# The large weight loads of the later layers moved in nine pieces between the rows of maxima of heads 10 to 14

### What is the reference?

```python
def reference(x, ctx, mask, ...):              # x (2, 512, 128), ctx (2, 32, 96), all float32
    x = x + attn(_layernorm(x), Wq, Wk, Wv, Wo)          # 16 heads of 64, 4 key heads, rope, alibi
    x = x + xattn(_layernorm(x), ctx, mask, ...)         # 8 heads of 64 over 32 context rows
    x = x + ffn(_layernorm(x), ln1, w_qkv, w_proj, ln2, gate, w1, w2)
    return x

def ffn(x, ...):
    x = x + msa(layernorm(x), w_qkv, w_proj)             # 16 heads of 8
    x = x + moe(layernorm(x), gate, w1, w2)
    return x

def moe(x, gate_w, gate_b, w1, w2):            # w1 (8, 128, 512), w2 (8, 512, 128)
    one_hot = one_hot(argmax(x @ gate_w + gate_b), 8)
    h = gelu(einsum('td,edh->teh', x, w1))
    return einsum('te,ted->td', one_hot, einsum('teh,ehd->ted', h, w2))
```

### Which lines change?

The loads behind the plan are taken out. In heads 10 to 14, at the entries `("st", v, 0)` and `("st", v, 2)`, SyncE issues `wm`, then `w1s` in four pieces of two experts, then `w2s` in four pieces of one hidden tile, 0.5 MB each. The waits on `e_w1` and `e_w2` count four pieces.

```diff
+WEIGHTS_AT = (10, 11, 12, 13, 14)
...
                 elif e[0] == "m" and e[1] >= ROWS_PE:
                     maximum_row(e[1])
+                elif e[0] == "st" and e[2] in (0, 2) and e[1] in WEIGHTS_AT:
+                    n = 2 * WEIGHTS_AT.index(e[1]) + e[2] // 2
+                    if n == 9:
+                        continue
+                    if n == 0:
+                        sp.wait_ge(p_done, 2)
+                        sp.dma_start(wm, w_msa).then_inc(s_later, 16)
+                    elif n < 5:
+                        sp.wait_ge(a_wlo, 2)
+                        some = slice(2 * n - 2, 2 * n)
+                        sp.dma_start(w1s[:, some], w1.rearrange("e d h -> d e h")[:, some]).then_inc(e_w1, 16)
+                    else:
+                        for s in range(2):
+                            sp.wait_ge(a_qaux[s], 32)
+                        sp.dma_start(w2s[:, n - 5], w2[:, n - 5]).then_inc(e_w2, 16)
...
-            sp.wait_ge(a_whi, 2)
-            sp.wait_ge(a_wlo, 2)
-            for c in range(2):
-                half = slice(c * E // 2, (c + 1) * E // 2)
-                sp.dma_start(w1s[:, half], w1.rearrange("e d h -> d e h")[:, half]).then_inc(e_w1, 16)
-            sp.wait_ge(a_qaux[0], 32)
-            sp.wait_ge(a_qaux[1], 32)
-            sp.dma_start(w2s[:], w2).then_inc(e_w2, 16)
-            sp.wait_ge(p_done, 2)
-            sp.dma_start(wm, w_msa).then_inc(s_later, 16)
...
-            pe.wait_ge(e_w1, 32)
+            pe.wait_ge(e_w1, 64)
...
-            act.wait_ge(e_w2, 16)
+            act.wait_ge(e_w2, 64)
```

### What does the profiler show before the change?

How to read it: one execution, slowest core, us unless ns; L and a number is a source line. 1 busy time by engine, 2 the same in 40 slices (tenths; PEclk the granted TensorE clock), 3 DMA queues, 4 the chain that set the end, 5 groups by cost and what they waited for, 6 DMA issues and landing times. The chain is left out here.

```text
span 212.8 us, 3379 instructions; the slowest of 8 cores (205.2 to 212.8 us)
## 1 busy us (share of the span) xinstructions
PE 192.8 (91%) x1233; PEld 127.5 (60%) x1233; DVE 150.0 (70%) x272; ACT 108.6 (51%) x193; POOL 104.5 (49%) x86
## 2 busy tenths in 40 slices
PE   8489989999999899999999999927998899987994
PEld 8367767645466445564564554815995544466994
DVE  1468859887899979899989786625867886126324
ACT  2358896778875676655345443071223376750020
POOL 7233566579468875857875746066012890001000
PEclk9758999999999999999999999995799999999999
DMA  5983264651006431504200079800000000000000
GB/s 110 230 217 73 53 148 100 154 129 25 0 5 146 100 70 26 125 5 106 65 1 1 1 224 346 313 11 3 0 0 3 0 0 3 0 3 0 0 5 12
DMA packets 10349, 14.97 MB, mean 70 GB/s; under 512 B 4091, under 2 KB 5243, under 8 KB 10172
## 3 DMA queue, kind: packets, MB, share of 16 engines
q1 hardware_dynamic: 10332, 14.75, 27.9%
HBM read 8.36 MB, written 0.07 MB: 40 GB/s over the span
## 5 line engine op out<-in xcount | busy, mean ns | idle before, releaser
L1204 ACT ACTIVATE probs<-bank 128x512 f32<-128x512 f32 x64 | 37.5, 600 | 28.4 <-PE bank L565 27.7
L1319 POOL TENSOR_TENSOR psums<-psums,probs 128x512 f32<-128x512 f32 x32 | 44.9, 1405 | 8.9 <-ACT probs L1204 7.0
L924 DVE TENSOR_REDUCE mneg<-bank 128x1 fp32r<-128x512 f32 x64 | 42.0, 672 | 10.2 <-PE bank L533 9.6
L533 PE MATMUL bank<-khaux,qaux 96*128 96x512 f32 x64 | 29.1, 463 | 2.4 <-DVE mneg L924 1.0
L572 PE MATMUL bank<-probs,vst 128*64 128x512 f32 x128 | 30.8, 604 | 0.0
L564 PE MATMUL bank<-qaux,khaux 97*128 97x512 f32 x64 | 28.6, 446 | 0.5 <-ACT probs L1204 0.5
L626 PE MATMUL bank<-onesb 128*128 128x128 bf16 x360 | 26.6, 234 | 1.2 <-DVE onesb L834 1.1
L1319 POOL TENSOR_TENSOR psums<-probs 128x512 f32<-128x512 f32 x16 | 20.4, 1276 | 12.1 <-ACT probs L1204 12.1
L626 PEld LDWEIGHTS bank<-onesb 128*128 128x128 bf16 x360 | 24.1, 107 | 3.4 <-DVE onesb L834 1.1
L565 PE MATMUL bank<-qfull,klohi 128*128 128x512 f32 x64 | 25.5, 399 | 0.0
L533 PEld LDWEIGHTS bank<-khaux,qaux 96*128 96x128 f32 x64 | 19.6, 309 | 9.8 <-DVE mneg L924 5.6
(11 more groups left out here) (194 smaller groups left out, 311.8 us busy)
## 6 DMA issues: line engine op xcount, KB each, us to landing
qfull<-qhi SPq DMA_DIRECT2D x16, 128.0 KB, 2.4
qfull<-qlo SPq DMA_DIRECT2D x16, 128.0 KB, 2.4
warena<-in_w SPq DMA_DIRECT2D x2, 1024.0 KB, 10.0
w2s<-in_w SPq DMA_DIRECT2D x1, 2048.0 KB, 18.2
qaux<-qhi SPq DMA_DIRECT2D x15, 128.0 KB, 2.3
cossin<-in_cos_sin SPq DMA_DIRECT2D x1, 512.0 KB, 7.3
warena<-in_rest_w SPq DMA_DIRECT2D x1, 512.0 KB, 9.4
prepw<-in_prep_w SPq DMA_DIRECT2D x1, 512.0 KB, 11.2
```

The lines of the kernel that those rows point to most:

```text
L533: nc.tensor.matmul(MAXB[t % 2][:], qaux[0:MROW, u].rearrange("k (q t) -> k t q", t=QT)[:, t], khaux[0:MROW, g], start=True, stop=True).the ...
L924: nc.vector.tensor_reduce(mneg[:, n % 2, t:t + 1], MAXB[t % 2][:], AX.X, ALU.max, negate=True).then_inc(a_mx, 1)
L1204: nc.scalar.activation(probs[:, n % 4, t], STB[t % 2][:], ACT.Exp, scale=HD ** -0.5).then_inc(a_exp, 1)
L1319: ins = nc.gpsimd.tensor_tensor(sums, probs[:, n % 4, 0] if t == 1 else sums, probs[:, n % 4, t], ALU.add)
```

### How long did it take before?

| | |
|---|---|
| time, median of 3 runs (lowest to highest) | 214.82 us (214.15 to 215.7) |
| profiled execution: its own time | 214.62 us |
| its span, slowest core (core 7) | 212.8 us |
| spans of cores 0 to 7 | 212.2, 208.7, 210.4, 210.2, 205.2, 211.7, 207.7, 212.8 us |
| granted TensorE clock of cores 0 to 7 | 0.976, 0.975, 0.974, 0.984, 0.992, 0.975, 0.992, 0.959 |
| busy: TensorE, VectorE, ScalarE, GpSimd | 91%, 70%, 51%, 49% |
| DMA | 14.97 MB, mean 70 GB/s |

### What happened to the run time?

Run time went down by 0.66%.

The kernel with the change took 213.37 us (median of 20 runs), against 214.89 us for the kernel before beside it; the ratio is 0.9934, with a 95% interval of 0.991 to 0.9958. So about 1.5 us were won, a little over a quarter of the 5.4 us that were forecast. The ratio and its interval are taken over the fast runs alone; in the slow ones, up to 227.76 us, the cores of one die show a lower clock.

The account below looks back on a forecast made before the run. The prediction took the stage from the first attention's last heads to the second layer norm as bound by the last big load, `wm`. Gains of 3.8, 1.0 and 0.6 us gave 214.8 - 5.4 = 209.4 us, range 207.6 to 212.0.

Parts of the forecast that it names:

- the 5.4 us that were forecast: Last heads of first attention to second layer norm: gain of 3.8 us, 1.0 us and some 0.6 us.
- the added traffic: Heads 10 to 14: two pieces a head, 4.6 us, fit a 4.8 us period; about no loss, at most 1 us.
- the sum of two pieces per period: Heads 10 to 14: two half-megabyte pieces take 4.6 us of the 4.8 us between two rows of maxima.
- The price of 2.3 us: Loads: 2.3 us per half megabyte, from all 4.5 MB taking from 119.77 to 140.3 us.
- The rival named in one sentence: Rows queue behind a megabyte each; TensorE waits 2.3 us for three heads, 7 us in all, 216.5 us; no own chance.
- What the change removes: Before the second layer norm: load wait and slow-clock score products leave the path, 5.4 us.
- GpSimd's wait for the last load: At the mask line: `wm` loaded earlier, `qfull` cleared in idle time, `rstd` starts about 138.85; 3.8 us less.
- the score products behind it: TensorE after the `rstd` gap: full clock halves the first pair's 2.08 us, 1.0 us; second pair some 0.6 us.

### Why was the prediction wrong?

The step that failed is the one on the added traffic: that two half-megabyte pieces a head, at 2.3 us each, fit into the 4.8 us between two rows of maxima (the 2 KB that TensorE waits for before the first scores of a head), so that a row finds its queue nearly empty, with about no loss and at most 1 us. Measured, the piece that decided took 6.0 to 7.2 us to land on the eight cores, and the attention ended 4.6 us later between the slowest cores (3.0 us in the mean of the cores, 2.5 of them from the change).

- **The main cause** is one row behind one piece. The second piece, placed behind the entry of tile 2 in head 10, is not issued directly behind the row of head 11, as the sum of two pieces per period takes for granted: SyncE walks the plan in order, and there it first waits for and issues four operand copies. So 0.5 MB go out at 99.81 us on core 5, 3.3 us ahead of the row of head 12, with two more copies between. The row lands in 5.1 us instead of 2.0 (3.9 to 5.9 us on the eight cores), and TensorE, which got to this row 1.3 us after its landing before the change, stands for 1.5 to 3.1 us on every core. With that piece alone moved to head 14, the row took 2.0 us, no core waited, and the kernel took 209.38 us; with only that piece left among the rows and the other eight back behind the attention, every core waited for the row again, 0.9 to 2.4 us, and the kernel took 215.04 us.
- **The clock made it larger, on the cores that set the time.** Where the wait was 2.5 us or more (cores 1, 5 and 7), the granted clock fell to half behind it (the lower of its two levels, 1.2 GHz), and the matmuls went from 0.40 to 0.63 us; that adds 1.4 us on core 5. With 24 matmuls whose result nobody uses in the wait, the clock stayed full and the kernel took 211.03 us, 2.3 us less, with the row still late.
- **Why it was not seen**: the prediction took the period from the rows of heads 13 and 14, 4.8 us apart with only one small load between, and not from the row of head 12, which follows six operand copies and has the least to spare (1.3 us on core 7 before, against 2.0 to 3.9 us for the other heads from 11 to 15). Between the rows of heads 11 and 12 lay 8.2 us on core 7 before the change, more than the sum asked for, and the row was late all the same: a rate over a period says nothing of what stands ahead of one transfer. The price of 2.3 us was the rate of 4.5 MB issued back to back, not the time that one piece takes to land.
- **The rival named in one sentence**, that rows queue behind the pieces and TensorE waits, had the right mechanism. It put 2.3 us on three heads, 7 us in all (its terms give 216.4 us, not the 216.5 us it names); it was one head, 2.5 us on the slowest core, and 1.4 us of clock. The row of head 13 was as late, up to 7.2 us to landing, but it had more to spare and cost nothing.
- **What the change removes** was sized well for the slowest core. The prediction said that GpSimd's wait for the last load would leave the path (3.8 us; `rstd` now starts 0.09 us behind the variances), and that the score products behind it would run at full clock (1.0 and 0.6 us; the two pairs went from 2.08 and 2.07 to 1.13 us each): 5.4 us. On core 7, from which these terms were read, the part behind the attention went from 77.0 to 71.5 us, 5.5 us; on core 4, which hardly waited, it fell by 0.3 us. The time foreseen, 209.4 us, is that of the kernel with the one piece moved, 209.38 us; that they agree to 0.02 us is chance, as its runs lie between 208.97 and 209.95 us.

Left open: why a half-megabyte piece of `w1` takes 6.8 us to land there. On core 5 the DMA engines moved 106 and 46 GB/s from 100 to 104 us and 337 GB/s only from 104 on; no run tells apart the loads of the other cores, the operand copies and the issue itself. Open too is how much of the row's delay is its place in SyncE's queue: with all pieces issued by ScalarE, no piece was in that queue and the row still took up to 8.0 us, but the pieces also came at other moments.

### What carries over to other kernels?

Before bulk loads go into a pipelined stage, list for each small transfer that an engine waits for what is issued ahead of it, and how much time it has to spare; the one with the least to spare decides, not the average of the traffic. Issue a piece directly behind such a transfer, where it did no harm here (two pieces within 1.8 us behind the row: 2.0 us to landing), and not ahead of it; issuing the pieces from ScalarE instead of SyncE did not help (215.84 us). And time that is won behind a stage can be lost in it on each core by a different amount, so make up the account by core, and from a point ahead of the change: the same core reached the first scores of head 10 up to 1.7 us earlier or later in the two executions compared.

### What did the runs show of the hardware?

- A 2 KB transfer that takes 2.0 us behind two 128 KB copies took 3.9 to 5.9 us with 0.5 MB ahead of these in its own queue, and 4.3 to 8.0 us with no large piece in its queue but pieces issued by another engine, one of them 0.55 us ahead of it on the core with 8.0 us.
- In the kernel after, idle times of TensorE of 1.5 and 1.6 us left the clock full in what followed; those of 2.5 to 3.1 us were each followed by a stretch of 2 us at 0.50 to 0.54. The length of the idle time alone does not decide: with only one piece left among the rows, an idle time of 1.7 us was followed by a stretch at 0.50, and with the pieces issued by ScalarE one of 2.8 us was followed by full clock.
